# A 16-batch attention and gating kernel: setup work and loads in another order, the last batch's store by quarters

### What is the reference?

```python
x = L0_attn_x                        # 16 x 512 x 256
xn = _layernorm(x, axis=-1)
# attention: rope, logits mixed over the heads by Wpre, softmax, mixed by Wpost
logits = jnp.einsum('bhid,bhjd->bhij', q, k) * SCALE
logits = jnp.einsum('bhij,gh->bgij', logits, Wpre)
attn = jax.nn.softmax(logits, axis=-1)
attn = jnp.einsum('bhij,gh->bgij', attn, Wpost)
out = jnp.einsum('bhij,bhjd->bhid', attn, v)
...
# local network, twice:
x = x + o @ wo                       # o: attention in windows of 128, l2-normed q and k, xpos rotary
h = layernorm(shift_token(x)) * lg + lb
a, g = jnp.split(h @ w1 + b1, 2, axis=-1)
x = x + (a * jax.nn.gelu(g, approximate=False)) @ w2 + b2
...
s = _L0_attn_ref(xn, ...)
g = _silu(_L0_ffn_ref(xn, ...))
x = x + s * g
```

### What was edited?

The constant loads are issued in another order and counted by three semaphores instead of one. The engines' waits for all loads and tables at the start are gone; each step of the first batch waits for the group that it reads. VectorE's tables and splits, and ScalarE's, move into the first batch's `scale`, `talk_k` and `talk_v`. The last batch's silu, gating and store go by four quarters of 128 tokens. `FIRST_ORDER` is a new permutation of the same steps (only its head is shown; the steps `bound`, `gated`, `sigmoid`, `silu` and `store` in it do nothing in the first batch).

```diff
 FIRST_ORDER = """
-silu expand.0 part.0 expand.1 part.1 qkv.0.0 join.0.0 scores.0 scores.1 expand.2 qkv.0.1 q_turn.0.0 mixers.0
-k_turn.0.0 part.2 join.0.1 scores.2 scores.3 mix.0 expand.3 qkv.0.2 k_turn.0.1 part.3 q_turn.0.1 expand.4 join.0.2
+bound gated sigmoid.0 expand.0 part.0 expand.1 part.1 expand.2 scores.0 scores.1 qkv.0.0 join.0.0 part.2 mixers.0
+qkv.0.1 q_turn.0.0 join.0.1 k_turn.0.0 qkv.0.2 mix.0 scores.2 q_turn.0.1 scores.3 expand.3 k_turn.0.1 join.0.2 part.3
...
-        once = [
-            (ident[:], a["ident"]), (mask[:], a["mask"]),
-            (rope_cos[:], a["rope_cos"]), (rope_sin[:], a["rope_sin"]), (delta[:], a["delta"]),
-            (raw_w_qk, a["w_qk"]), (b_qk[:], a["b_qk"]), (raw_w_v, a["w_v"]), (b_v[:], a["b_v"]),
-            (w_pre[:], a["w_pre"]), (w_post[:], a["w_post"]), (w_out[:], a["w_out"]),
-            (b_out[:], a["b_out"]), (xpos, a["xpos"]),
+        first_of_all = [(ident[:], a["ident"]), (raw_w_qk, a["w_qk"]), (b_qk[:], a["b_qk"])]
+        for_heads = [
+            (raw_w_v, a["w_v"]), (rope_cos[:], a["rope_cos"]), (rope_sin[:], a["rope_sin"]), (w_pre[:], a["w_pre"]),
+            (w_post[:], a["w_post"]), (delta[:], a["delta"]), (b_v[:], a["b_v"]),
         ]
+        once = [(xpos, a["xpos"])]
...
         @block.tensor
-            pe.wait_ge(loads, LOADED)
-
-            pe.wait_ge(tables, TABLES)
+            pe.wait_ge(first_loads, FIRST_LOADED)
...
             def talk_qk(step, at):
+                if now.first:
+                    pe.wait_ge(w_qk_split, 1)
...
             def talk_v(step):
+                if now.first:
+                    pe.wait_ge(w_v_split, 1)
...
                 if now.first:
+                    pe.wait_ge(loads, LOADED)
                     pe.wait_ge(qkv_lo_split, l + 1)
...
         @block.scalar
-            act.wait_ge(loads, LOADED)
+            act.wait_ge(first_loads, FIRST_LOADED)
 
             fn(w_qk_hi[:], raw_w_qk, ACT.Copy).then_inc(hi_split, 1)
-            fn(w_v_hi[:], raw_w_v, ACT.Copy).then_inc(hi_split, 1)
...
-            split_qkv_hi(0)
...
             def talk_k(step):
+                if now.first:
+                    act.wait_ge(heads_loads, HEADS_LOADED)
+                    fn(w_v_hi[:], raw_w_v, ACT.Copy).then_inc(hi_split, 1)
...
+            def talk_v(step):
+                if now.first:
+                    split_qkv_hi(0)
...
         @block.vector
-            dve.wait_ge(loads, LOADED)
...
             def scale(step):
+                if now.first:
+                    dve.wait_ge(hi_split, 1)
+                    v.tensor_tensor(w_qk_lo[:], raw_w_qk, w_qk_hi[:].bitcast(F32), ALU.subtract).then_inc(w_qk_split, 1)
                 dve.wait_ge(rstd_done, now.at(rstd_done, 1))
...
             def talk_k(step):
+                if now.first:
+                    dve.wait_ge(hi_split, 2)
+                    v.tensor_tensor(w_v_lo[:], raw_w_v, w_v_hi[:].bitcast(F32), ALU.subtract).then_inc(w_v_split, 1)
+                    dve.wait_ge(heads_loads, HEADS_LOADED)
+                    tables_of_heads()
...
             def talk_v(step):
...
+                if now.first:
+                    dve.wait_ge(loads, LOADED)
+                    tables_of_rotary()
+                    split_qkv_lo(0)
...
         @block.gpsimd
-            pool.wait_ge(loads, LOADED)
-            pool.wait_ge(tables, TABLES)
...
             def silu(step):
+                if now.b == B:
+                    for t in range(TW):
+                        pool.wait_ge(sig_done, now.at(sig_done, 0) - TW + t + 1)
+                        ins = g.tensor_tensor(x_mid[:, t, :], x_mid[:, t, :], x_tok[:, t, :], ALU.mult)
+                    ins.then_inc(silu_done, 1)
+                    return
...
             def gated(step):
+                if now.b == B:
+                    return
...
             def store(step):
+                pool.wait_ge(prefilled, now.at(prefilled, 0))
+                if now.b == B:
+                    pool.wait_ge(silu_done, now.at(silu_done, 0))
+                    for t in range(TW):
+                        pool.wait_ge(emptied["M0"], now.fill(("project", t), "M0", ago=1))
+                        g.tensor_tensor(s_tok[:, t, :], s_tok[:, t, :], x_mid[:, t, :], ALU.mult).then_inc(gated_done, 1)
+                        pool.wait_ge(gated_done, now.at(gated_done, 0) + t)
+                        pool.dma_start(out[B - 1, t * P:(t + 1) * P, :], s_tok[:, t, :], accum_op=ALU.add).then_inc(stored, 16)
+                    return
```

More of the change, by code:

```diff
@@ L161 @@
 FIRST_ORDER = """
-silu expand.0 part.0 expand.1 part.1 qkv.0.0 join.0.0 scores.0 scores.1 expand.2 qkv.0.1 q_turn.0.0 mixers.0
-k_turn.0.0 part.2 join.0.1 scores.2 scores.3 mix.0 expand.3 qkv.0.2 k_turn.0.1 part.3 q_turn.0.1 expand.4 join.0.2
-mixers.1 qkv.0.3 mix.1 q_turn.0.2 scores.4 scores.5 join.0.3 part.4 k_turn.0.2 q_turn.0.3 k_turn.0.3 local_scores.0.0
-mixers.2 scores.6 scores.7 local_scores.0.1 mix.2 sigmoid.0 weigh.0.0 mixers.3 local_scores.0.2 weigh.0.1 scores.8
-p_turn.0.0 weigh.0.2 mix.3 scores.9 p_turn.0.1 local_values.0.0 expand.5 mixers.4 part.5 expand.6 local_scores.0.3
@@ L167 @@
[L167 to L191, removed]
@@ L192 @@
-hide.1.0 hide.1.1 up.1.2 up.1.3 mix.31 hide.1.2 talk_v up.1.4 hide.1.3 values.7 up.1.5 talk_k hide.1.5 hide.1.4 talk_q
-project.3 down.1.0 down.1.1 down.1.2 down.1.3
+bound gated sigmoid.0 expand.0 part.0 expand.1 part.1 expand.2 scores.0 scores.1 qkv.0.0 join.0.0 part.2 mixers.0
+qkv.0.1 q_turn.0.0 join.0.1 k_turn.0.0 qkv.0.2 mix.0 scores.2 q_turn.0.1 scores.3 expand.3 k_turn.0.1 join.0.2 part.3
+mixers.1 expand.4 qkv.0.3 q_turn.0.2 k_turn.0.2 scores.4 scores.5 join.0.3 part.4 mix.1 q_turn.0.3 k_turn.0.3
@@ new lines @@
+local_scores.0.0 mixers.2 scores.6 weigh.0.0 local_scores.0.1 expand.5 scores.7 part.5 expand.6 p_turn.0.0 mix.2
+mixers.3 store local_scores.0.2 scores.8 weigh.0.1 scores.9 local_scores.0.3 mix.3 scores.10 p_turn.0.1 weigh.0.2
+local_values.0.0 weigh.0.3 values.0 local_values.0.1 silu mixers.4 part.6 local_scores.0.4 sigmoid.1 p_turn.0.2 mix.4
+scores.11 sigmoid.2 expand.7 local_scores.0.5 out_proj.0.0 weigh.0.4 weigh.0.5 local_values.0.2 p_turn.0.3 mixers.5
+scores.12 local_values.0.3 part.7 p_turn.0.4 local_scores.0.6 expand.8 mix.5 scores.13 out_proj.0.1 local_values.0.4
@@ new lines @@
+part.8 mixers.6 p_turn.0.5 weigh.0.6 scores.14 expand.9 mix.6 local_scores.0.7 local_values.0.5 p_turn.0.6 weigh.0.7
+scores.15 scores.16 out_proj.0.2 local_values.0.6 part.9 expand.10 p_turn.0.7 mixers.7 local_values.0.7 scores.17
+out_proj.0.3 mix.7 half_turn.0 mixers.8 part.10 scores.18 shift_turn.0 values.1 expand.11 scores.19 mix.8 mixers.9
+part.11 h_scale.0 scores.20 scores.21 expand.12 mix.9 mixers.10 h_turn.0 mix.10 part.12 scores.22 scores.23 project.0
+mixers.11 expand.13 up.0.0 part.13 up.0.1 hide.0.0 mix.11 up.0.2 hide.0.1 up.0.3 hide.0.2 hide.0.3 up.0.4 up.0.5
@@ new lines @@
+hide.0.5 hide.0.4 expand.14 scores.24 values.2 scores.25 scores.26 mixers.12 down.0.0 down.0.1 down.0.2 part.14
+expand.15 part.15 down.0.3 expand.16 x_turn.1 scores.27 mix.12 scores.28 mixers.13 part.16 sigmoid.3 qkv.1.0 scores.29
+scores.30 mix.13 mixers.14 expand.17 join.1.0 qkv.1.1 k_turn.1.0 scores.31 scores.32 join.1.1 part.17 expand.18 mix.14
+mixers.15 q_turn.1.0 qkv.1.2 k_turn.1.1 part.18 expand.19 scores.33 scores.34 mix.15 q_turn.1.1 join.1.2 part.19
+expand.20 qkv.1.3 values.3 mixers.16 k_turn.1.2 join.1.3 q_turn.1.2 part.20 scores.35 mix.16 q_turn.1.3 mixers.17
@@ new lines @@
+scores.36 k_turn.1.3 project.1 local_scores.1.0 scores.37 mix.17 weigh.1.0 mixers.18 scores.38 local_scores.1.1
+scores.39 expand.21 mix.18 mixers.19 part.21 p_turn.1.0 weigh.1.1 scores.40 local_scores.1.2 mix.19 scores.41
+weigh.1.2 scores.42 expand.22 p_turn.1.1 local_values.1.0 values.4 local_values.1.1 part.22 expand.23 mixers.20
+local_scores.1.3 scores.43 mix.20 weigh.1.3 p_turn.1.2 mixers.21 local_scores.1.4 scores.44 part.23 out_proj.1.0
+mix.21 local_scores.1.5 expand.24 p_turn.1.3 weigh.1.4 local_values.1.2 part.24 scores.45 scores.46 expand.25
@@ new lines @@
+weigh.1.5 local_values.1.3 mixers.22 local_scores.1.6 scores.47 out_proj.1.1 mix.22 mixers.23 local_scores.1.7
+p_turn.1.4 weigh.1.6 scores.48 mix.23 scores.49 p_turn.1.5 local_values.1.4 part.25 expand.26 mixers.24 values.5
+local_values.1.5 part.26 weigh.1.7 expand.27 p_turn.1.6 scores.50 mix.24 part.27 out_proj.1.2 local_values.1.6
+expand.28 p_turn.1.7 scores.51 scores.52 local_values.1.7 mixers.25 part.28 expand.29 scores.53 out_proj.1.3 mix.25
+half_turn.1 mixers.26 part.29 scores.54 scores.55 expand.30 mix.26 mixers.27 scores.56 shift_turn.1 part.30 mix.27
@@ L194 @@
+scores.57 project.2 mixers.28 scores.58 values.6 expand.31 h_scale.1 scores.59 mix.28 mixers.29 norm part.31 scores.60
+scores.61 mix.29 mixers.30 scale h_turn.1 x_turn.0 scores.62 scores.63 mix.30 mixers.31 up.1.0 up.1.1 hide.1.0
```

(56 more changed lines are left out.)

### What does the profiler show before the change?

How to read it: one execution, slowest core, us unless ns; L and a number is a source line. 1 busy time by engine, 2 the same in 40 slices (tenths; PEclk the granted TensorE clock), 3 DMA queues, 4 the chain that set the end, 5 groups by cost and what they waited for, 6 DMA issues and landing times. The chain is left out here.

```text
span 5126.0 us, 184535 instructions
## 1 busy us (share of the span) xinstructions
PE 4968.1 (97%) x76184; PEld 4078.3 (80%) x76184; DVE 3403.0 (66%) x8316; ACT 3111.0 (61%) x8075; POOL 2884.7 (56%) x2500
## 2 busy tenths in 40 slices
PE   6999999999999999999999999999999999999998
PEld 5787888878878788788787877878788788878887
DVE  6557676676766667666676666767667676676765
ACT  4566655666655666556665566565566655666655
POOL 4547555465655656555565555655546555465653
PEclk9999999999999999999999999999999999999999
DMA  2312112121111211112111111112112122121111
GB/s 85 119 51 86 46 74 75 42 69 70 54 74 46 74 58 54 74 46 78 54 54 74 66 62 50 64 64 74 54 61 71 46 74 71 45 70 63 57 62 30
DMA packets 61215, 325.84 MB, mean 64 GB/s; under 512 B 6368, under 2 KB 23776, under 8 KB 43488
## 3 DMA queue, kind: packets, MB, share of 16 engines
q1 hardware_dynamic: 49632, 297.26, 15.4%
q0 software_dynamic: 10752, 16.78, 1.7%
HBM read 288.33 MB, written 34.08 MB: 63 GB/s over the span
## 5 line engine op out<-in xcount | busy, mean ns | idle before, releaser
L1575 POOL TENSOR_TENSOR q_lo<-q_mix,q_hi 128x512 fp32r<-128x512 f32 x512 | 662.1, 1293 | 863.0 <-ACT q_hi L1041 862.7
L1054 ACT ACTIVATE probs<-bank_S,neg_max 128x512 f32<-128x512 f32 x1024 | 699.0, 684 | 725.2 <-DVE neg_max L1307 639.1
L759 PE MATMUL bank_S<-k_hi,q_lo 128*128 128x512 f32 x2048 | 879.4, 429 | 35.3 <-POOL q_lo L1575 21.6
L1307 DVE TENSOR_REDUCE neg_max<-bank_S 128x1 f32<-128x512 f32 x1024 | 697.0, 687 | 295.8 <-PE bank_S L761 290.7
L761 PE MATMUL bank_S<-k_hi,q_hi 128*128 128x512 f32 x2048 | 806.3, 394 | 0.0
L760 PE MATMUL bank_S<-k_lo,q_hi 128*128 128x512 f32 x2048 | 805.6, 393 | 0.0
L1570 POOL TENSOR_TENSOR q_mix<-q_rope,w_pre 128x256 f32<-128x256 f32 x1024 | 633.1, 646 | 43.4 <-POOL q_lo L1575 0.9
L776 PEld LDWEIGHTS bank_M<-mixer_n,probs 64*64 64x64 f32 x32768 | 530.5, 135 | 155.9 <-issue 135.8
L776 PE MATMUL bank_M<-mixer_n,probs 64*64 64x64 f32 x32768 | 597.9, 221 | 8.1 <-DVE o_locT_lo L1416 3.4
L1601 POOL TENSOR_TENSOR l_probs<-l_probs,l_inv 128x1024 f32<-128x1024 f32 (+1 forms) x256 | 430.2, 1688 | 273.6 <-DVE l_inv L1410 272.8
L1586 POOL TENSOR_TENSOR inv_norms<-norms_c,minus_half 128x16 f32<-128x16 f32 x128 | 418.1, 3266 | 251.2 <-DVE norms_c L1344 249.2
(11 more groups left out here) (157 smaller groups left out, 11372.0 us busy)
## 6 DMA issues: line engine op xcount, KB each, us to landing
w_qkv_hi<-split_qkv SPq DMA_DIRECT2D x30, 1536.0 KB, 9.7
w_qkv_lo<-split_qkv SPq DMA_DIRECT2D x30, 1536.0 KB, 6.4
w_hi<-split SPq DMA_DIRECT2D x30, 1408.0 KB, 6.1
w_lo<-split SPq DMA_DIRECT2D x30, 1408.0 KB, 6.1
w_hi<-split SPq DMA_DIRECT2D x30, 768.0 KB, 5.4
w_lo<-split SPq DMA_DIRECT2D x30, 768.0 KB, 7.2
w_o_hi<-split_o SPq DMA_DIRECT2D x30, 512.0 KB, 3.7
w_o_lo<-split_o SPq DMA_DIRECT2D x30, 512.0 KB, 4.7
```

Of the source, the lines that this page charges most:

```text
L759: mm(bank[k][:], q_lo[q], k_hi[:, s, :], start=(s == 0), stop=False)
L1054: fn(probs[:, n % PB, :], bank[k][:], ACT.Exp, bias=neg_max[:, n % 2:n % 2 + 1], accum_out=row_sum[:, n % 4:n % 4 + 1]).then_inc(emptied[k ...
L1307: v.tensor_reduce(neg_max[:, n % 2:n % 2 + 1], bank[k][:], AX.X, ALU.max, negate=True)\
L1575: g.tensor_tensor(q_lo[:, c % QB], q_mix[:], q_hi[:, c % QB].bitcast(F32), ALU.subtract)\
```

### How long did it take before?

| what | value |
|---|---|
| median of 3 runs | 5136.95 us |
| the profiled execution: its time / its span | 5127.82 us / 5126.0 us |
| TensorE busy (matmul) | 4968.1 us, 97% of the span |
| VectorE busy | 3403.0 us, 66% |
| ScalarE busy | 3111.0 us, 61% |
| GpSimd busy | 2884.7 us, 56% |
| TensorE busy from 0 to 32 us | 0.30 us |
| TensorE busy from 40 to 60 us, granted clock | 14.53 us, 0.84 |
| TensorE busy from 60 to 80 us, granted clock | 20.00 us, 0.99 |
| VectorE busy from 60 to 80 us | 18.23 us |
| TensorE busy from 5100 to 5120 us | 10.80 us |

### What happened to the run time?

New time over old: 0.9959, so close to no change.

The changed kernel took 5116.53 us (median of 6 runs, 5110.45 to 5117.01), the kernel before 5135.95 us beside it (6 runs, 5133.04 to 5141.85). The ratio is 0.9959 with a 95% interval of 0.9949 to 0.9970: about 21 us faster, 15 to 26 by the interval (the two medians are 19.4 apart). Run once more, with the kernel before beside it again, it came to 0.9961 (0.9947 to 0.9974).

A forecast was written before the change was run, and what follows sets the result against it. The prediction took TensorE to bound the kernel, its matmuls filling 97% of the span. Start 11 us, tail 3.5 and new order 0 summed to about 14.5 us of 5137: 5122 us predicted, range 5113 to 5132.

The forecast's parts named there:

- First transpose near 13 us: Kernel start: with VectorE's tables and splits no longer ahead of x, TensorE's first transpose comes 18 to 19 us earlier.
- Of 18.5 us, 11 are kept: First batch: setup behind the v heads, about 6 us, and matmuls at the lower clock leave 11 us of the earlier start.
- The new list of steps is worth 0: First batch's new order: same work, TensorE already nearly full from 60 us on, so 0, give or take 5 us.
- The tail wins 3.5 us: Kernel end: only one quarter's gating, a shorter issue and a quarter of the transfer follow the last projection; about 3.5 us.
- the risk: Kernel end: three earlier quarters' issues on GpSimd may push the last quarter back; no separate size given.
- The strongest way to be wrong: Mid first batch: TensorE's waits for VectorE and GpSimd, or lower clock, outweigh the start, about 20 us; time 5143 us.

### Why was the prediction right, and which term was mis-sized?

The main cause is the earlier start, together with the new list of steps that keeps it: neither does it alone. In the first batch TensorE idled 53.1 us up to the batch's end before the change and 40.1 after, and the first transpose went from 31.7 to 12.7 us. With all loads awaited at the start again, in the changed kernel, the first transpose came at 21.1 us, the end of the first batch 8.0 us later, and the kernel took 5124.3 us, a ratio of 0.9984 to the kernel before where the whole change has 0.9959. With the new list of steps alone, set on the old start, it took 5131.1 us, a ratio of 0.9995 whose interval includes no change. With the new start and tail but the old list it took 5124.1 us, a ratio of 0.9981. At the end of the first batch the list alone was 5.1 us ahead of the kernel before, the new start alone 3.2, and both together 16.2 (the mean of three traces; the kernel before has one).

- *First transpose near 13 us, 18 to 19 us earlier.* Right in number: 12.69 us, 19.0 earlier. Two errors of 0.8 us cancelled in it. x landed 5.6 us after its issue and not 6.4, and from the first statistics to the first transpose it took 5.7 us and not 4.9: the low part of w_qk, put into VectorE's idle time there, made GpSimd's small instruction beside it take 1.01 us in place of 0.20. The prediction also put the late start down to VectorE's tables and splits alone. With all loads awaited and the setup deferred the first transpose came at 21.1 us, so 8.4 us of the 19 were the wait for the loads.
- *Of 18.5 us, 11 are kept, since 6 us of VectorE's setup now lies behind the v heads.* Right in size: 11.3 us of lead at about 200 us. The mechanism was right too: TensorE's wait before the first scores grew from 5.5 to 8.8 us, and the wait of 4.65 us for the low part of w_qkv came on top. But no sum led to the 11, and the setup was longer than predicted, so that the size came out is in part luck. The setup there was 8.9 us and not 6.1, as the rotary tables took 5.55 us beside a busy GpSimd in place of 2.77 beside an idle one, and the first projection started at 45.6 us and not 43.5. With those tables moved forward to where VectorE and GpSimd were idle, they took 2.78 us, TensorE's 4.65 us wait for the low part of w_qkv was gone, and the first batch ended 7.0 us sooner than the mean of those three traces, 5.1 us of it idle time: that is about the price that the deferral had.
- *The new list of steps is worth 0, give or take 5 us.* This is the step that was mis-sized, in two ways. Behind the 200 us point the first batch took 205.3 us with the new list on the old start, where it took 210.5 before, and 203.3 to 206.6 over six traces with the new list against 210.5 and 210.9 with the old one: 5 to 6 us, whatever the start was. And the 11 us were credited to the start alone, though they needed the list: with the old list in the changed kernel only 3.6 us of lead was left at 200 us and 3.2 at the batch's end, because the first projection stands ahead of the first scores there and waits 17.2 us for the low part of w_qkv. The new list does the scores in that gap.
- *The tail wins 3.5 us.* Too much: 0.9 us in the two traces (24.8 to 23.9 us from VectorE's last instruction `x_mid<-x_tok` to the end), and 1.0 to 1.3 from the end of TensorE's last matmul (10.9 us in both traces with the old tail, 9.5 to 9.9 in five with the new one). The smaller last transfer won 2.4 us, from the end of the last issue to the end of the program 4.0 us in place of 6.3. The prediction named the risk that took 1.3 of them back and did not price it: GpSimd's four gatings and issues of 1.95 us each run one behind the other and start only when the last sigmoid quarter is through, so the last issue ended 5.8 us after TensorE's last matmul, where it had been 4.5. With two pieces in place of four, in one trace, the chain shrank from 7.8 to 5.4 us and the time from the last matmul to the end to 7.5 us. That is 3.4 us under the old tail, about what was predicted for four pieces.
- *The strongest way to be wrong, new waits in mid-batch of about 20 us,* did not happen: behind the 200 us point TensorE's idle time fell from 5.0 to 2.4 us.

The sum that the traces give is 11.3 us up to the 200 us point, 5.6 from there to the end of the first batch and 0.9 at the tail, 18 us, where 14.5 was predicted; the timed ratio says 21, with 15 to 26 as its interval, and 20 when both kernels were run again. The term of the tail was 2.5 us too large and that of the list 5 to 6 too small, so they partly cancelled. What the last 3 us between 18 and 21 are stays open; they lie within the interval.

### What carries over to other kernels?

Split one wait for all constants into waits by what reads them first: that gain, 8.4 us at the first transpose, was still 8.0 at the end of the first batch. Moving setup work behind the first useful work pays only as far as it lands where its engine is idle and nobody waits for it, and an instruction put where VectorE is idle can lengthen GpSimd's beside it, or be lengthened by it (0.20 to 1.01 us and 2.77 to 5.55 us here); ask which step reads its result next, and whether the order of steps has other work to put in front of that reader. For a short tail, count the fixed costs of each piece on the engine that issues them before cutting it into more pieces.

### What did the hardware show that was not expected?

Three pieces of VectorE's setup took two to fourteen times longer where they ran beside GpSimd. The eight rotary tables took 2.77 us with GpSimd idle and 5.55 with GpSimd working on q. From the timelines of the changed kernel, VectorE and GpSimd at the same time:

```profile
21.48 2.39 POOL L1578 TENSOR_TENSOR t_q<-q_rope,rope_sin 128x1024 f32<-128x1024 f32 x1 [10.35 <-ACT q_rope L1037]
21.89 2.53 DVE L1286 TENSOR_TENSOR w_v_lo<-att,w_v_hi 128x512 fp32r<-128x512 f32 x1 [5.90 <-ACT w_v_hi L1042]
23.96 2.74 POOL L1581 TENSOR_TENSOR q_rope<-q_rope,rope_cos 128x1024 f32<-128x1024 f32 x1
24.35 2.38 DVE L1232 TENSOR_SCALAR w_pre<-w_pre 128x16 f32<-128x16 f32 x1
```

In the kernel before, with GpSimd idle, w_v_lo took 0.68 us and the 16 columns of w_pre 0.17:

```profile
15.67 0.17 DVE L1213 TENSOR_SCALAR w_pre<-w_pre 128x16 f32<-128x16 f32 x1 [14.71 <-DMA ln_w<-in_ln_w]
...
19.84 0.68 DVE L1225 TENSOR_TENSOR w_v_lo<-att,w_v_hi 128x512 fp32r<-128x512 f32 x1
```

In the changed kernel each of the two ends close after GpSimd's own instruction does (24.42 after 23.87, 26.73 after 26.70), as if it had waited for it. The low part of w_qkv, from 42.00 us on, met an idle GpSimd and took its 3.36 us as before. It goes the other way too: GpSimd's 4-column instruction at 9.01 us took 1.01 us in place of 0.20 and ended at 10.02, just behind VectorE's low part of w_qk (9.96). With all loads awaited at the start that low part ran one step later, beside GpSimd's next instruction, which took 2.12 us in place of 1.04. The Trainium skill, on the page "SBUF — State Buffer", section "Who interferes with whom", has it so: an instruction of VectorE with two inputs in SBUF contends with one of GpSimd that reads SBUF, one in a 2-port mode contends with GpSimd too, and the loser blocks until the other is done. The rows of this case agree.

TensorE's busy time for the first batch differs by several us between executions of one program: up to the batch's end the same instructions were busy for 354.9, 356.3 and 359.7 us. After the waits of 8.8 and 4.65 us near 40 us the first seven and the first nine matmuls of 512 columns took 0.63 us or more, with a granted clock of 0.50, and those behind 0.39 to 0.40, with 1.00. The granted clock does not show all of it. In the execution of 354.9 us the first matmuls of this shape took 0.63 us or more from 16.1 to 18.8 us, in that of 359.7 us from 16.5 to 22.2, and the granted clock of both stretches is given as 1.00. What made them long is open.
